# Opening order of a fused cross-attention kernel: value weights third, first keys by pieces then values, six matmuls on ones, an earlier mask, later eviction of step 1's keys

## What was changed

- The first half of the value weights is loaded right behind the first two context pieces, then the constants and the mask, then context pieces 2 to 5.
- TensorE first does six matmuls on a tile of ones (448 columns wide, into a bank that is not in use yet). Then it projects the keys of pieces 0 and 1 one piece at a time, then values part 0 (the matmuls with the value weights' remainder last) and part 1, then the keys of pieces 2 to 5, then the queries. Before, the order was keys 0, keys 1, values 0, keys 2, values 1, queries.
- The four GpSimd and VectorE remainders of the first row become six on VectorE.
- The mask lies elsewhere (in six stretches of 250 columns), is turned into its additive form earlier, and the key loads of step 0 no longer wait for its store.
- In step 1 the keys' first eviction moves behind the first two exponentials on ScalarE, the row maximum of unit 1 goes ahead of the second key remainder on VectorE, and TensorE does three quarters of the second key part before the first turned maximum, one quarter behind it, and the whole third part after the second unit's scores.

```diff
 EPS = 1e-5
+WARM = 6
...
         v_flat = v_sb[:, :, :].rearrange("p c n -> p (c n)")
-        mask_bias = v_flat[0:B, 3 * D:3 * D + S]
+        mask_bias = v_sb[0:B, 0:6, DH:DH + S // 6]
         mask_i = mask_bias.bitcast(I32)
         q_raw = att
+        warm = p_sum[:, 0].rearrange("p j n -> p (j n)")
         q_flat = q_nat[:, :, :, :, :].rearrange("p s g b l -> p (s g b l)").bitcast(F32)
...
         consts_set = sem("consts_set")
+        warm_set = sem("warm_set")
         ones_cleared = sem("ones_cleared")
...
-        LO_V = (0, 1, 3, 5)
...
         def piece(b, i):
...
             if b == 0:
-                if i in LO_V:
-                    return c_lo_ready_v, LO_V.index(i) + 1
-                return c_lo_ready, (2, 4).index(i) + 1
-            return c_lo_ready, 2 + (b - 1) * NP + i + 1
+                return c_lo_ready_v, i + 1
+            return c_lo_ready, (b - 1) * NP + i + 1
...
             if t == 0:
-                return ("k", 0), ("k", 1), ("v", 0), ("k", 2), ("v", 1), ("v", 2)
+                return ("k", 0), ("v", 0), ("v", 1), ("k", 1), ("k", 2), ("v", 2)
             return ("k", 0), ("k", 1), ("k", 2), ("v", 0), ("v", 1), ("v", 2)
...
             sp.wait_ge(wk_loaded[0], 16)
-            load_piece(0, 2)
-            load_piece(0, 3)
+            sp.dma_start(wv_raw[:, 0], wvT[:, 0]).then_inc(wv_loaded[0], 16)
             sp.dma_start(const_sb[:, :], constants).then_inc(consts_loaded, 16)
-            sp.dma_start(wv_raw[:, 0], wvT[:, 0]).then_inc(wv_loaded[0], 16)
-            load_piece(0, 4)
-            load_piece(0, 5)
-            sp.dma_start(mask_i, maskT).then_inc(mask_loaded, 16)
+            sp.dma_start(mask_i, maskT.rearrange("b (c n) -> b c n", c=6)).then_inc(mask_loaded, 16)
+            for i in range(2, NP):
+                load_piece(0, i)
             sp.dma_start(x_raw, xT).then_inc(x_loaded, 16)
...
             sp.wait_ge(rows_set, 1)
-            sp.dma_start(kk[100:100 + B, 0].bitcast(F32), mask_bias).then_inc(mask_loaded, 16)
+            sp.dma_start(kk[100:100 + B, 0].bitcast(F32).rearrange("b (c n) -> b c n", c=6),
+                         mask_bias).then_inc(mask_loaded, 16)
             for j in range(NJ):
-                sp.dma_start(kk[KR:KR + 1, j].bitcast(F32), mask_bias[0:1]).then_inc(mask_row_loaded[j], 16)
-            sp.wait_ge(mask_loaded, 32)
+                sp.dma_start(kk[KR:KR + 1, j].bitcast(F32).rearrange("b (c n) -> b c n", c=6),
+                             mask_bias[0:1]).then_inc(mask_row_loaded[j], 16)
             for j in range(NJ):
                 load_keys(0, j)
+            sp.wait_ge(mask_loaded, 32)
             for i in range(NR):
...
                     if step % 8 == 0:
-                        if t == 0 and n == 0:
-                            pe.wait_ge(wv_lo_ready, 1)
                         if t == 2 and n == 0:
...
-            def project_first_k(q):
-                for i in (2 * q, 2 * q + 1):
-                    pe.wait_ge(c_hi_ready, i + 1)
+            pe.wait_ge(warm_set, 1)
+            for _ in range(WARM):
+                nc.tensor.matmul(ps_rows[0:PW, 0, 0:HW], warm[:, 0:PW], warm, start=True, stop=True)
+            def project_first_k(i):
+                q, half = divmod(i, 2)
+                pe.wait_ge(c_hi_ready, i + 1)
                 pe.wait_ge(wk_lo_ready, 1)
-                if bank_taken(0, "k", q):
+                if half == 0 and bank_taken(0, "k", q):
                     pe.wait_ge(*bank_taken(0, "k", q))
-                bank = part_bank(0, "k", q)[:, 0:SQ]
-                keys = slice(q * SQ, (q + 1) * SQ)
+                bank = part_bank(0, "k", q)[:, half * SP_:(half + 1) * SP_]
+                keys = slice(i * SP_, (i + 1) * SP_)
                 for k in range(KT):
                     nc.tensor.matmul(bank, wk_lo[:, 0, k], c_hi[:, k, keys], start=False, stop=False)
-                for i in (2 * q, 2 * q + 1):
-                    pe.wait_ge(*low_split(0, i))
+                pe.wait_ge(*low_split(0, i))
                 for k in range(KT):
                     mm = nc.tensor.matmul(bank, wk_hi[:, 0, k], c_lo[:, k, keys], start=False, stop=(k == KT - 1))
-                mm.then_inc(kproj_done, 1)
+                if half:
+                    mm.then_inc(kproj_done, 1)
+            def project_first_v():
+                pe.wait_ge(wv_hi_ready, 1)
+                bank = part_bank(0, "v", 0)
+                for c in range(2):
+                    keys, cols = slice(c * SC, (c + 1) * SC), slice(c * DH, (c + 1) * DH)
+                    for k in range(KT):
+                        nc.tensor.matmul(bank[0:SC, cols], c_hi[:, k, keys], wv_hi[:, 0, k],
+                                         start=(k == 0), stop=False, skip_group_check=True)
+                        nc.tensor.matmul(bank[0:SC, cols], c_lo[:, k, keys], wv_hi[:, 0, k],
+                                         start=False, stop=False, skip_group_check=True)
+                pe.wait_ge(wv_lo_ready, 1)
+                for c in range(2):
+                    keys, cols = slice(c * SC, (c + 1) * SC), slice(c * DH, (c + 1) * DH)
+                    for k in range(KT):
+                        mm = nc.tensor.matmul(bank[0:SC, cols], c_hi[:, k, keys], wv_lo[:, 0, k],
+                                              start=False, stop=(k == KT - 1), skip_group_check=True)
+                mm.then_inc(vproj_done, 1)
...
             project_first_k(1)
-            project_v(0, 0, 8)
-            project_first_k(2)
+            project_first_v()
             project_v(0, 8, 16)
+            for i in range(2, NP):
+                project_first_k(i)
             project_q()
...
             score_rows(0)
-            project_k(1, 1)
+            project_k(1, 1, range(0, 3))
             turn_max(0)
-            project_k(1, 2, range(0, 2))
+            project_k(1, 1, range(3, 4))
             score_keys(0, 0)
             score_rows(1)
-            project_k(1, 2, range(2, 4))
+            project_k(1, 2)
             project_v(1, 0, 3)
...
                     act.wait_ge(pv_done, t - 2)
-                if t == 0 and n == 1:
+                if t == 1 and n == 0:
+                    act.wait_ge(c_lo_ready_v, NP)
+                if t == 2 and n == 0:
                     act.wait_ge(mask_loaded, 32)
                         act.wait_ge(mask_row_loaded[j], 16)
-                if t == 1 and n == 0:
-                    act.wait_ge(c_lo_ready, 2)
-                    act.wait_ge(c_lo_ready_v, len(LO_V))
                 c = (g % 2) * 2 * NV + 2 * n
...
             split_hi(0, 1)
+            split_wv_hi(0)
+            act.wait_ge(consts_loaded, 16)
+            evict_k_hi(0, 0)
             split_hi(0, 2)
             split_hi(0, 3)
-            act.wait_ge(consts_loaded, 16)
-            evict_k_hi(0, 0)
-            split_wv_hi(0)
+            evict_v(0, 0)
             split_hi(0, 4)
+            split_hi(0, 5)
+            evict_v(0, 1)
             evict_k_hi(0, 1)
-            split_hi(0, 5)
-            evict_v(0, 0)
             evict_k_hi(0, 2)
             split_wk_hi(1)
-            evict_v(0, 1)
             for g in range(NG):
...
+            evict_max(0)
...
             act.wait_ge(wv_lo_last_ready, 1)
+            exps(0, AB)
             evict_k_hi(1, 0)
-            evict_max(0)
             evict_k_hi(1, 1)
-            exps(0, AB)
             evict_k_hi(1, 2)
...
+            nc.vector.memset(warm, 1.0).then_inc(warm_set, 1)
             nc.vector.memset(ones[:, :, :], 0.0).then_inc(ones_cleared, 1)
...
             split_lo(1)
-            split_lo(3)
-            dve.wait_ge(consts_loaded, 16)
-            evict_k_lo(0, 0)
             dve.wait_ge(wv_hi_ready, 1)
                                     ALU.subtract).then_inc(wv_lo_ready, 1)
-            evict_k_lo(0, 1)
-            split_lo(5)
+            dve.wait_ge(consts_loaded, 16)
+            evict_k_lo(0, 0)
+            split_lo(2)
+            split_lo(3)
             dve.wait_ge(mask_loaded, 16)
             nc.vector.tensor_copy(ident_r[:, :], ident[:, 0:PW]).then_inc(ident_ready, 1)
+            split_lo(4)
+            split_lo(5)
+            evict_k_lo(0, 1)
             evict_k_lo(0, 2)
...
             evict_k_lo(1, 0)
+            row_max(1)
             evict_k_lo(1, 1)
-            row_max(1)
             evict_k_lo(1, 2)
...
             pool.wait_ge(rows_set, 1)
-            split_lo(0, 2)
-            split_lo(0, 4)
             pool.wait_ge(consts_loaded, 16)
```

## The computation

```python
Q = (x @ Wq.T + bq).reshape(B, L, 32, 16)          # x: 32 x 56 x 512
K = (context @ Wk.T + bk).reshape(B, S, 32, 16)    # context: 32 x 1500 x 512
V = (context @ Wv.T + bv).reshape(B, S, 32, 16)
scores = einsum('bhld,bshd->bhls', Q, K) / 4
scores = where(mask[b, s] != 0, scores, -inf)
attn = softmax(scores)
y = x + einsum('bhls,bshd->blhd', attn, V).reshape(B, L, 512) @ Wo.T + bo
out = layernorm(y) * ln_g + ln_b
```

## Where the time went without the edit

| what | value |
|---|---|
| three runs | 481.77, 481.4, 480.02 us (median 481.4) |
| the profiled execution's own time | 481.24 us |
| its span, slowest core (core 2) | 479.3 us |
| spans of the cores | 476.1 to 479.3 us |
| granted TensorE clock, mean of a core | 0.998 to 0.999 |
| busy TensorE / VectorE / ScalarE / GpSimd | 460.4 / 354.5 / 210.5 / 88.6 us |
| HBM read | 18.28 MB |

### Its profile

One profiled execution on the slowest core, in us unless ns is written; L12 is line 12 of the kernel. 1 busy time (PEld: TensorE's weight loads), 2 busy tenths in 40 slices (PEclk: granted clock), 3 DMA queues, 4 the chain that ended last, 5 costly groups with the idle time before them and its releaser, 6 DMA issues. The chain is left out here.

```text
span 479.3 us, 10927 instructions; the slowest of 8 cores (476.1 to 479.3 us)
## 1 busy us (share of the span) xinstructions
PE 460.4 (96%) x4613; PEld 418.1 (87%) x4613; DVE 354.5 (74%) x405; ACT 210.5 (44%) x404; POOL 88.6 (18%) x67
## 2 busy tenths in 40 slices
PE   1899999999999999999999999999999999999995
PEld 1697989989898998989899898989999798998983
DVE  2554797768777876787787678767867777786975
ACT  3544443465534334455534433355544334344543
POOL 5303000053200000033400000024500000000773
PEclk9999999999999999999999999999999999999999
DMA  7968443538264651558344561637525762442701
GB/s 189 294 176 232 99 98 81 114 97 202 55 131 93 184 114 25 122 120 209 71 101 99 163 129 34 145 75 203 123 61 119 189 147 49 98 98 57 159 3 40
DMA packets 20481, 57.48 MB, mean 120 GB/s; under 512 B 9352, under 2 KB 9480, under 8 KB 20176
## 3 DMA queue, kind: packets, MB, share of 16 engines
q1 hardware_dynamic: 20432, 56.78, 50.5%
HBM read 18.28 MB, written 0.46 MB: 39 GB/s over the span
## 5 line engine op out<-in xcount | busy, mean ns | idle before, releaser
L942 DVE TENSOR_REDUCE p_sum_sb<-p_ring_sb 125x112 f32<-125x1344 f32 x60 | 154.8, 2581 | 58.7 <-ACT p_ring_sb L746 57.4
L930 DVE TENSOR_REDUCE ps_rows<-ps_rows 112x1 f32<-112x1500 f32 x64 | 110.3, 1723 | 12.0 <-PE ps_rows L424 11.8
L746 ACT ACTIVATE p_ring_sb<-ps_keys 125x448 f32<-125x448 f32 x191 | 97.1, 543 | 37.3 <-PE ps_keys L446 35.8
L446 PEld LDWEIGHTS ps_keys<-qt_sb,kk_sb 99*125 99x125 f32 x764 | 97.6, 188 | 5.3 <-ACT p_ring_sb L746 0.4
L446 PE MATMUL ps_keys<-qt_sb,kk_sb 99*125 99x112 f32 x764 | 98.8, 265 | 0.3 <-ACT p_ring_sb L746 0.3
L404 PE MATMUL ps_v<-wv_hi_sb,c_hi_sb 128*125 128x256 f32 x248 | 70.7, 285 | 0.0
L406 PE MATMUL ps_v<-wv_hi_sb,c_lo_sb 128*125 128x256 f32 x248 | 69.8, 281 | 0.0
L405 PE MATMUL ps_v<-wv_lo_sb,c_hi_sb 128*125 128x256 f32 x248 | 69.6, 281 | 0.0
L1115 POOL TENSOR_TENSOR qt_sb<-q_sb,const_sb 96x448 fp32r<-96x448 f32 x16 | 14.9, 931 | 293.2 <-PE ps_keys L446 278.3
L424 PE MATMUL ps_rows<-kk_sb,qt_sb 97*112 97x500 f32 x192 | 56.9, 404 | 0.0
L1103 POOL TENSOR_TENSOR c_lo_sb<-raw_sb,c_hi_sb 128x1000 fp32r<-128x1000 f32 x19 | 40.9, 2154 | 60.6 <-ACT c_hi_sb L705 60.6
(11 more groups left out here) (125 smaller groups left out, 672.3 us busy)
## 6 DMA issues: line engine op xcount, KB each, us to landing
kk_sb<-k_hi_sb SPq DMA_DIRECT2D x128, 187.5 KB, 3.3
kk_sb<-k_lo_sb SPq DMA_DIRECT2D x64, 187.5 KB, 3.1
raw_sb<-ctxT SPq DMA_DIRECT2D x21, 500.0 KB, 5.9
v_sb_sb<-ctxT SPq DMA_DIRECT2D x3, 500.0 KB, 11.7
p_ring_sb<-wvT SPq DMA_DIRECT2D x2, 512.0 KB, 12.8
p_ring_sb<-wqT SPq DMA_DIRECT2D x1, 1024.0 KB, 14.7
wo_out_sb<-woT SPq DMA_DIRECT2D x1, 1024.0 KB, 7.8
q_sb<-q_nat_sb SPq DMA_DIRECT2D x36, 28.0 KB, 1.9
```

Source lines behind the costliest of these rows:

```text
L446: mm = nc.tensor.matmul(key_bank(n)[0:SC, c * PW:(c + 1) * PW], kk[0:KR + 3, j, at:at + SC], q, start=True, stop=True)
L746: nc.scalar.activation(p_ring[0:SC, u % NPR, i * SH:(i + 1) * SH], key_bank(n)[0:SC, 0:SH * PW].rearrange("p (c n) -> p c n", c=SH), ACT.E ...
L930: nc.vector.tensor_reduce(m, ps_rows[0:PW, :, 0:SQ], AX.XY, ALU.max).then_inc(raw_max_ready, 1)
L942: nc.vector.tensor_reduce(p_sum[0:SC, t % 2, j], p_ring[0:SC, u % NPR].rearrange("p c n -> p n c"), AX.X, ALU.add).then_inc(sum_ready, 1)
```

## Measured

The edit hardly moved the run time (+0.27%).

The changed kernel takes 481.56 us (median of 22 runs). The kernel before, timed beside it 22 times, takes 480.04 us. The ratio is 1.0027, with a 95% interval of 1.0015 to 1.004: slower by 0.27%. The execution that was profiled took 482.75 us, and its slowest core spanned 480.9 us.

A forecast was written before the change was run, and what follows sets the result against it. TensorE was taken to bound the kernel, fed by loads in the opening. A gain of 2.8 us less 1.0 lost in step 1, near 2 us off 481.4, gave 479.4 us, range 477.3 to 481.3.

The forecast's parts named there:

- The opening's gain: Before the first scores: both value parts run on the first two context pieces while others arrive, gaining about 2.8 us.
- The six matmuls on ones at the start: Start of the opening: they only fill idle time; a warmer clock's gain falls in the wait for value weights.
- Step 1's loss: In step 1: new waits of 1.4 and 0.3 us against 0.7 us that goes, 1.0 us lost.
- The new waits: Step 1, TensorE: 1.4 us for the third key part's bank, 0.3 us ahead of the turned maximum.
- The 0.7 us that was set against them: Step 1, TensorE: existing waits in the profile before, 0.7 us, claimed to go with the change.
- The step that failed most: Opening to end: with TensorE busy 460.4 of 479.3 us, a microsecond taken in the opening arrives nearly whole.
- The rival way to slower: Late piece or VectorE leaves the opening 0.5 us; delayed row maximum costs step 1 2 us; 482.9 us, no own chance.

## Review

### Why the prediction was wrong

The changed kernel takes 1.0027 of before, and the forecast was a gain of 2 us, 0.4% (2.8 gained less 1.0 lost, rounded up). The measured 481.56 us is 0.26 us above the range that was given, and on the other side of the kernel before. That distance flatters the forecast: it was counted from 481.4 us, the median of three runs, where the kernel before took 480.04 us beside the changed one. The change was forecast as 2.0 us less and came out as 1.5 us more.

**The opening's gain was nearly right, 2.8 us predicted for 2.5.** The prediction took it from doing two value parts on the first context pieces while the others arrive. TensorE starts its first query projection at 24.3 us for 26.9, and its first scores at 36.0 us for 38.5 (means of the cores). Not priced was that the earlier query projection now meets the load of the query weights, a wait of 0.5 to 1.3 us on three of eight cores.

**The six matmuls on ones at the start were rightly given nothing.** Without them the changed kernel took 480.38 us, 1.0009 of before, and reached its first scores as early (35.8 us). Added alone to the old kernel they gave 0.998 (0.9971 to 0.9989), but on a chip where the old kernel itself ran at a lower clock than elsewhere, so that a gain isn't shown.

**Step 1's loss was mis-sized, 1.0 us for 1.9.** The new waits, one for a freed bank ahead of the third key part and one ahead of the turned maximum, were as predicted (1.4 and 0.3 us predicted; 1.3 and 0.2 in the trace), but two terms were wrong. The 0.7 us that was set against them was the wait of the slowest core in one trace; over the cores of before it is 0.2 to 0.9 us or none, 0.4 in the mean. And the clock was left out: on three of eight cores TensorE fell to 1.2 GHz for 3.4 us just behind the wait, which costs them 1.6 us more, 0.6 in the mean. Put into the old kernel alone, the new order of step 1 gave 483.06 us, 1.0059 of before (1.0038 to 1.008). With six matmuls in the wait no core lost its clock there, and the kernel stood at 1.0001 of before (0.9981 to 1.002) for 1.0027 (1.0015 to 1.004); the intervals overlap, but in the timed runs a mean clock of 0.995 or less stood in 4 of 96 records of a core for 48 of 168.

**The step that failed most was that a microsecond taken from TensorE's path in the opening reaches the end nearly whole.** It rested on slices of 12 us in which TensorE was busy nine tenths or more. Such slices show that TensorE had work, not by how much its operands were early. The transfers of keys were hardly early. In the changed kernel 14 of 24 changes of batch row take 0.1 us or more longer than the same stretch before, 12.7 us over the eight cores, where before has none. Of these, 8.7 us are two waits for key transfers, of 1.5 and 2.1 us, with half clock for 3.4 and 6.8 us; one of the two cores is the slowest. With one 500 KB piece loaded behind the first keys instead of ahead of them the trace had 1.5 of the 12.7 us and no half clock, and the time was 1.0012 (0.9994 to 1.0029).

**The rival way to slower had one size right, by luck.** It had the opening give only 0.5 us and step 1 lose 2 us because the delayed row maximum holds back the units behind it. Step 1 did lose 1.9 us, but by the wait for the key bank and the clock; TensorE waits for the row maximum only 0.2 us. And the opening gave 2.5.

The main cause of the measured outcome, then: 2.5 us gained in the opening, 1.9 lost to step 1's wait and its half clock, 1.6 lost at the changes of row, mostly to late keys and the half clock with them, 0.3 in the tail, as means of the cores in the two traces. The large losses fall on some cores only, and the time is that of the slowest. Over the timed runs the slowest core averages 479.8 us after and 478.2 before (in another set of runs), and the mean of all cores 477.3 and 476.7: most of the loss is a wider spread of the cores.

It would be wrong to say that step 1's new order spoiled a good opening. With that order undone and all else kept, the kernel took 482.02 us, 1.0041 of before (1.0014 to 1.0067), and the same with the later piece 1.004 (1.0018 to 1.0062). The mean of the cores was that of before (476.8 for 476.7 us), the slowest core 1.9 us longer. In the one trace of the first, the slowest core gained nothing in the opening and lost 3.8 us to late keys and half clock. In that of the second, two cores that came early met a wait of ScalarE until the first step's key transfers were done, which TensorE felt as 2.3 and 2.5 us, with half clock behind, and a third waited 2.6 us for the query weights. Neither order of step 1 lets the opening's gain through. Without the ones this version took 0.9986 (0.997 to 1.0002), at best a gain of 0.3%, on the chip where the old kernel ran at a lower clock.

Three things stay open. Why the key transfers take longer at the changes of row after the change (7.8 us to landing for 5.2 on the same core) isn't settled: the order of loads there is the same, a trace doesn't show where the cores stand against each other, and the number of such waits changes from trace to trace (3 of 24 without the ones). The kernels with the new opening read lower without the ones in both pairs (1.0009 for 1.0027, 0.9986 for 1.0041), but these pairs were not timed side by side, the second of them on different chips; whether the ones do harm there was not told apart. And the 0.3 us of the tail were not looked into; they stand in the trace without the ones too.

### What to carry to other kernels

A busy share of 9 tenths doesn't say that a gain ahead of it will arrive: look for the transfers that land just before they are needed, at every change of tile, and ask whether they can come earlier too. Price a new wait on TensorE with the clock that may fall behind it, and where a wait can't be avoided, try real or idle matmuls in it. Where the metric is the slowest core, a loss that strikes one core in four can be paid in full, and a gain on the mean isn't collected.

### What the runs showed of the hardware

- A wait of 1.3 us between dense matmuls came with half of TensorE's clock for 3.4 us on 3, 4, 2 and 3 of 8 cores in four kernels with that wait, and a wait of 2.1 us with 6.8 us. Which core is struck changed from trace to trace.
- Six matmuls in the same wait (1.5 us busy) kept the clock at 1.00 there on all eight cores of the trace. In the timed runs a core's mean clock was 0.995 or less in 4 of 96 records with them and in 48 of 168 without.
- A granted clock of 0.81 stood on all eight cores for 6.9 to 15.2 us from 19 us on, in the trace of the new opening without the ones and with step 1 in its old order, with TensorE fully busy, and then full clock again.
- Key matmuls 250 columns wide start 0.11 to 0.12 us apart at the full clock (17.87, 17.98, 18.09 us on core 7 of the changed kernel), those of 500 columns 0.22 us: cutting them into pieces costs next to nothing.
